# Decoder block on one core: cross attention in groups of 128 query rows of one batch, four heads per step, with the softmax division moved to the output

## The diff under test

`attend` is written anew, and everything in the old one for relative scores, unused here, goes. A group is now 128 query rows of one batch, and a step (a quad) takes the four heads of one chunk of 128 features: four score products of 32 partitions each, at four row positions of TensorE, into four PSUM banks. Queries, keys and values of a whole batch are loaded at once, double buffered. The probabilities are not scaled: the exponentials are transposed as they are, ScalarE copies two of a quad's four transposed tiles out of PSUM and VectorE the other two. Once in a group of four quads the 16 columns of inverse sums are taken together, spread over the output's layout with 16 small products against the identity, copied, and multiplied with the output as it leaves PSUM. Scores run two quads ahead. The loops over units are unrolled in the program. The zeroed query buffer and its memset on GpSimd go.

```diff
--- before.py
+++ after.py
@@ -192,14 +192,6 @@
-BATCHES_AT_ONCE = 2
-ROWS = 64
...
@@ -210,484 +202,6 @@
-def attend(nc, stage, q_t, k_t, v, out_t, rel=None, beside=None):
...
@@ -1314,6 +828,256 @@
+QUAD_RING = 4
+TURNED_RING = 3
+def attend(nc, stage, q_t, k_t, v, out_t, beside=None):
+    batches = q_t.shape[0]
+    groups = batches * ROW_BLOCKS
+    quads = groups * CHUNKS
+    lead = 2
+    with ExitStack() as ctx:
+        mem = Memory(nc, ctx, f"{stage}_attend")
+        ident = mem.sbuf("ident", [P, P])
+        queries = [mem.sbuf(f"queries{n}", [P, CHUNKS, SEQ]) for n in range(2)]
+        keys = [mem.sbuf(f"keys{n}", [P, CHUNKS, SEQ]) for n in range(2)]
+        values = [mem.sbuf(f"values{n}", [P, TOK_TILES, D_MODEL]) for n in range(2)]
+        probs = [mem.sbuf(f"probs{n}", [P, HEADS_PER_CHUNK, SEQ]) for n in range(QUAD_RING)]
+        probs_t = [mem.sbuf(f"probs_t{n}", [P, HEADS_PER_CHUNK, TOK_TILES, BLOCK_ROWS]) for n in range(TURNED_RING)]
+        low = mem.sbuf("low", [P, QUAD_RING, HEADS_PER_CHUNK])
+        total = mem.sbuf("total", [P, 2, CHUNKS * HEADS_PER_CHUNK])
+        inverse = mem.sbuf("inverse", [P, CHUNKS * HEADS_PER_CHUNK])
+        out = [mem.sbuf(f"out{n}", [P, CHUNKS, BLOCK_ROWS]) for n in range(2)]
+        ps_scores = mem.psum("ps_scores", [P, HEADS_PER_CHUNK, SEQ])
+        ps_turned = mem.psum("ps_turned", [P, 2, TOK_TILES, BLOCK_ROWS])
+        ps_out = mem.psum("ps_out", [P, CHUNKS, BLOCK_ROWS])
+        ps_spread = mem.psum("ps_spread", [P, CHUNKS, BLOCK_ROWS])
...
+        block = ctx.enter_context(nc.Block())
+        @block.sync
+        def _(sp):
+            def load(batch):
+                if batch >= 2:
+                    for g in range(HEADS_PER_CHUNK):
+                        sp.wait_ge(scored[g], CHUNKS * ROW_BLOCKS * (batch - 1))
+                sp.dma_start(queries[batch % 2][:, :, :],
+                             by_partition(q_t, batch * (D_MODEL * SEQ), [[SEQ, P], [P * SEQ, CHUNKS], [1, SEQ]])
+                             ).then_inc(queries_in[batch % 2], 16)
+                sp.dma_start(keys[batch % 2][:, :, :],
+                             by_partition(k_t, batch * (D_MODEL * SEQ), [[SEQ, P], [P * SEQ, CHUNKS], [1, SEQ]])
+                             ).then_inc(keys_in[batch % 2], 16)
+                if batch >= 2:
+                    sp.wait_ge(values_summed, CHUNKS * ROW_BLOCKS * (batch - 1))
+                sp.dma_start(values[batch % 2][:, :, :],
+                             by_partition(v, batch * (D_MODEL * SEQ),
+                                          [[D_MODEL, P], [P * D_MODEL, TOK_TILES], [1, D_MODEL]])
+                             ).then_inc(values_in[batch % 2], 16)
+            def store(group):
+                sp.wait_ge(out_ready, group + 1)
+                sp.dma_start(by_partition(out_t, group // ROW_BLOCKS * (D_MODEL * SEQ)
+                                          + group % ROW_BLOCKS * BLOCK_ROWS,
+                                          [[SEQ, P], [P * SEQ, CHUNKS], [1, BLOCK_ROWS]]),
+                             out[group % 2][:, :, :]).then_inc(out_stored[group % 2], 16)
+            load(0)
+            for group in range(groups):
+                if group % ROW_BLOCKS == 0 and group // ROW_BLOCKS + 1 < batches:
+                    load(group // ROW_BLOCKS + 1)
+                store(group)
+            for n in range(2):
+                sp.wait_ge(out_stored[n], 16 * groups // 2)
+        @block.gpsimd
+        def _(pool):
+            identity_matrix(pool, nc, ident, ident_zeroed, ident_ready)
+            if beside:
+                beside(pool)
+        @block.tensor
+        def _(pe):
+            def scores(quad):
+                group, chunk = quad // CHUNKS, quad % CHUNKS
+                batch, row_block = group // ROW_BLOCKS, group % ROW_BLOCKS
+                if row_block == 0 and chunk == 0:
+                    pe.wait_ge(queries_in[batch % 2], 16 * (batch // 2 + 1))
+                    pe.wait_ge(keys_in[batch % 2], 16 * (batch // 2 + 1))
+                for g in range(HEADS_PER_CHUNK):
+                    if quad > 0:
+                        pe.wait_ge(scores_read[g], quad)
+                    nc.tensor.matmul(ps_scores[:, g, :],
+                                     queries[batch % 2][D_HEAD * g:D_HEAD * (g + 1), chunk,
+                                                        row_block * BLOCK_ROWS:(row_block + 1) * BLOCK_ROWS],
+                                     keys[batch % 2][D_HEAD * g:D_HEAD * (g + 1), chunk, :],
+                                     start=True, stop=True).then_inc(scored[g], 1)
+            def transpose(quad, g):
+                pe.wait_ge(exps, HEADS_PER_CHUNK * quad + g + 1)
+                if g % 2 == 0 and (quad > 0 or g > 0):
+                    pe.wait_ge(turned_copied_act, 2 * quad + g // 2)
+                if g % 2 == 1 and (quad > 0 or g > 1):
+                    pe.wait_ge(turned_copied_dve, 2 * quad + g // 2)
+                for t in range(TOK_TILES):
+                    last = nc.tensor.transpose(ps_turned[:, g % 2, t, :],
+                                               probs[quad % QUAD_RING][:, g, t * P:(t + 1) * P], ident[:, :])
+                last.then_inc(turned, 1)
+            def values_product(quad):
+                group, chunk = quad // CHUNKS, quad % CHUNKS
+                batch = group // ROW_BLOCKS
+                if chunk == 0 and group % ROW_BLOCKS == 0:
+                    pe.wait_ge(values_in[batch % 2], 16 * (batch // 2 + 1))
+                if chunk == 0 and group > 0:
+                    pe.wait_ge(out_ready, group)
+                pe.wait_ge(turned_copied_act, 2 * quad + 2)
+                pe.wait_ge(turned_copied_dve, 2 * quad + 2)
+                for t in range(TOK_TILES):
+                    for g in range(HEADS_PER_CHUNK):
+                        first = chunk * P + g * D_HEAD
+                        last = nc.tensor.matmul(ps_out[D_HEAD * g:D_HEAD * (g + 1), chunk, :],
+                                                values[batch % 2][:, t, first:first + D_HEAD],
+                                                probs_t[quad % TURNED_RING][:, g, t, :],
+                                                start=(t == 0), stop=(t == TOK_TILES - 1), skip_group_check=True)
+                last.then_inc(values_summed, 1)
+            def spread_inverse(group):
+                pe.wait_ge(inverted, group + 1)
+                if group > 0:
+                    pe.wait_ge(spread_copied, group)
+                for chunk in range(CHUNKS):
+                    for g in range(HEADS_PER_CHUNK):
+                        head = HEADS_PER_CHUNK * chunk + g
+                        last = nc.tensor.matmul(ps_spread[D_HEAD * g:D_HEAD * (g + 1), chunk, :],
+                                                inverse[:, head:head + 1].to_broadcast([P, D_HEAD]), ident[:, :],
+                                                start=True, stop=True, skip_group_check=True)
+                last.then_inc(spread, 1)
+            pe.wait_ge(ident_ready, 1)
+            for quad in range(lead):
+                scores(quad)
+            for quad in range(quads):
+                if quad + lead < quads:
+                    scores(quad + lead)
+                transpose(quad, 0)
+                transpose(quad, 1)
+                if quad > 0:
+                    values_product(quad - 1)
+                transpose(quad, 2)
+                transpose(quad, 3)
+                if quad % CHUNKS == CHUNKS - 1:
+                    spread_inverse(quad // CHUNKS)
+            values_product(quads - 1)
+        @block.scalar
+        def _(act):
+            def exponential(quad, g):
+                act.wait_ge(scores_read[g], quad + 1)
+                head = HEADS_PER_CHUNK * (quad % CHUNKS) + g
+                nc.scalar.activation(probs[quad % QUAD_RING][:, g, :], probs[quad % QUAD_RING][:, g, :], ACT.Exp,
+                                     bias=low[:, quad % QUAD_RING, g:g + 1], scale=-1.0,
+                                     accum_out=total[:, quad // CHUNKS % 2, head:head + 1]).then_inc(exps, 1)
+            def copy_turned(quad, g):
+                if quad >= TURNED_RING:
+                    act.wait_ge(values_summed, quad - TURNED_RING + 1)
+                act.wait_ge(turned, HEADS_PER_CHUNK * quad + g + 1)
+                nc.scalar.activation(probs_t[quad % TURNED_RING][:, g, :, :], ps_turned[:, g % 2, :, :],
+                                     ACT.Copy).then_inc(turned_copied_act, 1)
+            for quad in range(lead):
+                for g in range(HEADS_PER_CHUNK):
+                    exponential(quad, g)
+            for quad in range(quads):
+                issued = quad + lead
+                if issued < quads:
+                    exponential(issued, 0)
+                copy_turned(quad, 0)
+                if issued < quads:
+                    exponential(issued, 1)
+                copy_turned(quad, 2)
```

(75 more changed lines are left out.)

395 lines of the change are left out of this document (removed).

## The program it belongs to

```python
q = split_heads(x @ Wq + bq)          # 8 x 16 heads x 512 x 32
k = split_heads(context @ Wk + bk)
v = split_heads(context @ Wv + bv)
scale = 1.0 / np.sqrt(D_HEAD)
scores = jnp.einsum('bhqd,bhkd->bhqk', q, k) * scale
attn = jax.nn.softmax(scores, axis=-1)
out = jnp.einsum('bhqk,bhkd->bhqd', attn, v)
out = out.transpose(0, 2, 1, 3).reshape(B, S, D_EMBED)
return out @ Wo + bo
```

## Where the time went without the edit

| What | Value |
| --- | --- |
| Time, median of 3 runs (lowest to highest) | 4640.59 us (4639.61 to 4650.42) |
| The profiled execution: its own time / its span | 4648.29 us / 4646.7 us |
| Busy over the span: PE, DVE, ACT, POOL | 3827.9, 2087.4, 1754.5, 1148.4 us |
| First `attend`: first exponential to issue of the last store | 2058.51 to 2543.75 us |
| Second `attend`: first exponential to issue of the last store | 2817.90 to 3303.57 us |
| Second `attend`, stretch 2980 to 3180 us: PE, DVE, ACT busy; granted clock | 178.17, 142.95, 139.08 us; 0.97 |
| First `attend`, stretch 2280 to 2500 us: PE, DVE, ACT busy; granted clock | 195.15, 158.04, 153.07 us; 0.97 |
| Self attention, stretch 950 to 1300 us: PE, DVE, ACT busy; granted clock | 324.50, 191.17, 197.18 us; 1.00 |
| Quad step inside a unit of the self attention: starts of L1268 on DVE | 1067.21, 1071.54, ... 1085.16, 1089.48 us |

### Its profile

The page is one execution under the profiler, slowest core; times in us unless marked ns, Lnnn a source line. Parts: engine busy times, 40 slices in busy tenths (PEclk is TensorE's granted clock), DMA queues, the critical chain, the costliest instruction groups (busy, mean ns, idle before and its releaser), DMA issues. The chain is left out here.

```text
span 4646.7 us, 106380 instructions
## 1 busy us (share of the span) xinstructions
PE 3827.9 (82%) x40848; PEld 2326.4 (50%) x40848; DVE 2087.4 (45%) x4704; ACT 1754.5 (38%) x3620; POOL 1148.4 (25%) x1328
## 2 busy tenths in 40 slices
PE   8999899899999769979898767989874996996613
PEld 3333377677777434435454334545443774774301
DVE  0444455555555230027676366767535221222613
ACT  1333355555555111127676115767311221221100
POOL 0000000000000110000000106770102776776774
PEclk9999899999999989989999878999986998997856
DMA  5999955555554353420101432120352553555522
GB/s 169 363 386 392 372 187 212 220 220 220 211 193 170 134 199 138 149 95 18 52 18 35 167 145 84 54 90 20 100 219 65 146 148 103 157 162 157 182 88 97
DMA packets 429820, 736.32 MB, mean 158 GB/s; under 512 B 170960, under 2 KB 255088, under 8 KB 392176
## 3 DMA queue, kind: packets, MB, share of 16 engines
q1 hardware_dynamic: 280688, 560.33, 33.8%
q10 hardware_dynamic: 106752, 104.88, 6.6%
q0 software_dynamic: 42112, 67.18, 4.7%
HBM read 405.07 MB, written 327.16 MB: 158 GB/s over the span
## 5 line engine op out<-in xcount | busy, mean ns | idle before, releaser
L430 PE MATMUL cross_attend_ps_scores<-cross_attend_keys,cross_attend_queries 128*128 128x512 f32 x1024 | 543.0, 625 | 97.7 <-DMA cross_attend_queries<-q_t 97.7
L1911 POOL DMA_INDIRECT rows_in<-dispatch_tokens,dispatch_places x512 | 496.1, 969 | 161.4 <-issue 155.1
L1955 POOL DMA_INDIRECT gather_rows<-rows_out,gather_places x512 | 493.9, 965 | 152.6 <-issue 143.3
L543 ACT ACTIVATE cross_attend_probs<-cross_attend_probs,cross_attend_low 128x512 f32<-128x512 f32 x512 | 365.7, 714 | 332.6 <-DVE cross_attend_probs L623 331.4
L1268 DVE CUSTOM_DVE_ANT_0 self_attend_probs<-self_attend_ps_scores,self_attend_probs 128x512 f32<-128x512 f32 x512 | 330.6, 686 | 282.2 <-PE self_attend_ps_scores L1082 247.0
L623 DVE TENSOR_SCALAR_CACHE_REDUCE cross_attend_probs<-cross_attend_ps_scores 128x512 f32<-128x512 f32 x512 | 353.3, 690 | 222.8 <-PE cross_attend_ps_scores L430 221.1
L1204 ACT ACTIVATE self_attend_probs<-self_attend_probs,self_attend_low 128x512 f32<-128x512 f32 x512 | 364.4, 714 | 93.8 <-DVE self_attend_low L1268 93.8
L439 PEld LDWEIGHTS cross_attend_ps_turned<-cross_attend_ident,cross_attend_probs 128*128 128x128 f32 x2048 | 240.5, 141 | 281.3 <-issue 169.2
L2132 ACT ACTIVATE group_experts_middle<-group_experts_ps_middle 128x512 f32<-128x512 f32 x320 | 173.7, 595 | 500.4 <-PE group_experts_ps_middle L2085 497.6
L637 DVE COPY cross_attend_probs_t<-cross_attend_ps_turned 128x512 f32<-128x512 f32 x512 | 346.2, 676 | 32.6 <-PE cross_attend_ps_turned L439 32.6
L548 ACT ACTIVATE cross_attend_probs<-cross_attend_probs,cross_attend_inverse 128x512 f32<-128x512 f32 x512 | 359.0, 707 | 0.0
(11 more groups left out here) (182 smaller groups left out, 5182.9 us busy)
## 6 DMA issues: line engine op xcount, KB each, us to landing
relative_scores<-self_project_staging SPq DMA_DIRECT2D x128, 1024.0 KB, 8.4
self_attend_probs<-relative_scores SPq DMA_DIRECT2D x128, 1024.0 KB
self_attend_shifted_v<-in_relative_v SPq DMA_DIRECT2D x16, 2096.0 KB
rows_in<-route_zeros SPq DMA_DIRECT2D x2, 10240.0 KB
group_experts_rows<-rows_in SPq DMA_DIRECT2D x160, 128.0 KB
rows_out<-group_experts_result ACTq DMA_DIRECT2D x160, 128.0 KB
gathered<-gather_rows POOLq DMA_DIRECT2D x32, 512.0 KB
mixture_pair<-gathered SPq DMA_DIRECT2D x8, 2048.0 KB, 9.4
```

The source lines that it names most:

```text
L430: nc.tensor.matmul(ps_scores[:, tile % 2, :], queries[:, tile, :, :], keys[:, tile // (TILES // 2), tile // 2 % CHUNKS, :], start=True, st ...
L543: nc.scalar.activation(probs[:, tile, :], probs[:, tile, :], ACT.Exp, bias=low[:, tile:tile + 1], scale=-1.0, accum_out=total[:, tile:tile ...
L1911: pool.indirect_dma_start(out=rows_in, out_offset=bass.IndirectOffsetOnAxis(ap=places[half][:, n, part:part + 1], axis=0), in_=tokens[half ...
L1955: pool.indirect_dma_start(out=rows[half][:, n, part * SUB:(part + 1) * SUB], out_offset=None, in_=rows_out, in_offset=bass.IndirectOffsetO ...
```

## Expected

TensorE was taken to bound both cross attentions; 180 us less in the first half plus 155 us in the second, which ends with the dispatch, gave 4640 - 335 = 4305 us, range 4270 to 4360 us.

## Measured

The kernel now needs 7.2% less time.

The kernel takes 4310.75 us (median of 4 runs, 4308.11 to 4320.43) against 4645.51 us for the kernel before in the same comparison: the ratio is 0.9284, with a 95% interval of 0.9263 to 0.9304, so 7.2% faster. The forecast was 4305 us. The profiled execution has a span of 4308.8 us, 337.9 us less than the 4646.7 us before.

A forecast was written before the change was run, and what follows sets the result against it.

The forecast's parts named there:

- The bound: Both cross attentions before the change: TensorE bounds them, busy 178 of 200 us, with VectorE and ScalarE some 140.
- The step: Cross attention quad, priced from the self attention's 40 quads: 4.66 us in all, estimated at 4.7 us.
- The half: Each cross attention half: 64 quads and about 5 us of ends, 305 us instead of 485; first half saves 180 us.
- The dispatch: Second cross attention block: ends with GpSimd's indirect transfers near 3150 us instead of 3305, so 155 us less.
- the price of a full score product: Old cross attention scores: 75 tiles cost 81.1 us, 1.08 us each.
- a serial version: Cross attention, four 32-partition products one after another: quad 7.9 us, 64 quads 505 us, kernel about 4680 us; slower 0.02.

## Afterwards

### Why the prediction was right, and where a term of it was not

The main cause: TensorE bounds the cross attention, and the change lets four score products of 32 partitions run side by side at four row positions, 1.07 us for four instead of 3.43 us. With the scores alone contracted over 128 partitions again the new kernel took 4517.28 us instead of 4310.75, which is 206 us of the 335. At the same rows, with the same small products, it took 4742.4 us. There the four products took 3.63 us at the full clock, one after another, and the clock fell besides. So it is the four different positions that pay, not the smaller product. In the first block, where nothing else sets the end, the overlap is 114.5 us of the 182.6; in the second, 30 us of it are hidden behind the dispatch.

The Trainium skill has this under "TensorE: Matmul & The Clock Gate", section "Measured speedup vs the span model": a measured speedup of 3.07 is given there for four row tiles of 32 partitions and 512 columns. The runs here come out a little above it: 3.63 / 1.07 = 3.4 against the same small products one after another, and 3.43 / 1.07 = 3.2 against full ones.

**The bound.** The forecast said that TensorE bounds the old stage, because it was busy 178 of 200 us with the other engines near 140. That held: leaving ScalarE's scaling pass out of the old kernel took 61 us of 157 off that engine in a stretch of 220 us and only 23 us off the whole kernel.

**The step.** The forecast took a quad's time as the sum of TensorE's busy times for one quad of the self attention, which already had such steps: 4.66 us, rounded up to 4.7. Measured: 4.75 us. The kinds of work and their durations were right to within 3 ns, but that the sum came so near is in part luck. It left out every wait, though the self attention's own rows have 17.1 + 4.4 us of them in 40 quads, and it added up durations that reach into the next kind's. By the starts of the products in the new kernel's trace, with the waits taken off, a quad takes 1.07 + 1.02 + 1.09 + 0.99 us and 1.01 / 4 us of spreading, 4.42 us in all. The other 0.33 us are waits: 0.2 us for ScalarE's copy and some 0.15 us for VectorE within the score products.

**The half.** From the first exponential to the last store 305 us were forecast. In the first half the first exponential starts at 2049.0 us, the last product ends at 2360.5 us and the last store is issued at 2361.3 us, so it took 312 us. Of the 7 us missed, 3 are the 64 steps of 4.75 instead of 4.7 us, and the rest lies at the ends. Luck made them good at the start, for which the forecast had no term: the first exponential comes 10.9 us after the block begins and not 20.1 us. The old block clears its query buffer first and then waits for strips of 64 columns, so that its first product starts 17.3 us after the block begins (2055.7); the new one's starts after 8.1 us (2046.2), when the keys of the batch have come. This is read from the two traces; no run undid it. The block is 182.6 us shorter; 180 were forecast.

**The dispatch.** The forecast said that the second block would end with GpSimd's transfers near 3150 us on the old scale, some 353 us after its start, and not with the attention, so that it saves 155 us and not 180. It saved 154.5 and takes 356.0 us. The block ended 9.8 us after the last transfer's instruction where some 5 us were forecast, and the first transfer came 2 us earlier in the block than before. Without the dispatch the kernel took 4284.58 us, 26 us less, and the second block 325.5 us. A program that beforehand is through 160 us early can become the end of its block; it is read from the first and last issue of its transfers, not from a chain of waits, where it doesn't stand.

**What was mis-sized: the price of a full score product.** The forecast took 1.08 us a tile, from 81.1 us of busy time for 75 tiles, and from it that a serial version would take 7.9 us a quad and 4680 us in all, slower than before. Measured: 6.67 us a quad, 4517.28 us, 2.8% faster than before. So the new structure gains 129 us without any overlap of the products, which the forecast hadn't seen at all; it came out right because it took its total from the step of the other stage and never needed the split. The old rows had the better price too, by their starts: in the lines below, the two instructions of a full product take 0.96 and 0.86 us to the start of the next kind. Where these 129 us lie can be read in the old trace. The steady steps of the old kernel cost what that version's cost; on TensorE, from the timeline:

```profile
2242.34 1.12 PE L430 MATMUL cross_attend_ps_scores<-cross_attend_keys,cross_attend_queries 128*128 128x512 f32 x2
2243.30 0.60 PE L439 MATMUL cross_attend_ps_turned<-cross_attend_ident,cross_attend_probs 128*128 128x128 f32 x4
2243.74 1.02 PE L430 MATMUL cross_attend_ps_scores<-cross_attend_keys,cross_attend_queries 128*128 128x512 f32 x2
2244.60 0.60 PE L439 MATMUL cross_attend_ps_turned<-cross_attend_ident,cross_attend_probs 128*128 128x128 f32 x4
2245.13 0.65 PE L453 MATMUL cross_attend_ps_out<-cross_attend_probs_t,cross_attend_values 128*32 128x64 f32 x32
2245.71 1.12 PE L430 MATMUL cross_attend_ps_scores<-cross_attend_keys,cross_attend_queries 128*128 128x512 f32 x2
```

Two tiles take 2245.71 - 2242.34 = 3.37 us, four 6.74 us, against 6.67. But a half of 64 such steps would be 431 us, and it took 485 from the first exponential to the last store. The rest lies at the end of each unit of 64 rows, sixteen in a half, and at the change of batches, where the keys and queries had a single buffer. The view of waits gives TensorE 15.8 us for scaled tiles, 12.5 us for VectorE's copies and 12.4 us for the load, 40.7 us in all. Two of the unit's waits, and the load's:

```profile
2201.62 0.66 PE L439 MATMUL cross_attend_ps_turned<-cross_attend_ident,cross_attend_probs 128*128 128x128 f32 x4 [0.66 <-ACT cross_attend_probs L548]
...
2204.24 0.65 PE L453 MATMUL cross_attend_ps_out<-cross_attend_probs_t,cross_attend_values 128*32 128x64 f32 x32 [0.78 <-DVE cross_attend_probs_t L637]
```

```profile
2305.65 4.50 PE L430 MATMUL cross_attend_ps_scores<-cross_attend_keys,cross_attend_queries 128*128 128x512 f32 x6 [12.39 <-DMA cross_attend_queries<-q_t]
```

That these ends (54 us a half) and the 9 us at the start of the block make up most of the 68 us by which the block with full products is shorter than before (509.0 - 440.9) is read from the traces. Only the waits for scaled tiles were undone by a run: with the scaling pass left out of the old kernel they are gone, and the first block is 14 us shorter. The 13 us between 40.7 and 54 are not assigned.

**The moved division.** The forecast had no term for it and did not say whether the gain needs it. It is worth 23 us on the old kernel and 121 us on the new one, where ScalarE with the pass put back is busy 219.67 of 220 us and a quad takes 5.87 us instead of 4.75. Once TensorE's scores are cheap, the pass would be the next bound. So the parts have no fixed shares of the 335 us, though 206 for the overlap and 121 for the division, each undone alone, come near it together: what the division is worth depends on whether TensorE's scores are cheap.

### What to carry to other kernels

Price a restructured stage by a stage of the same kernel that already works that way, step by step from its rows, rather than by the old stage minus what goes. Take the pitch from start to start, with its waits, and not a sum of busy times, which came near here because an error of 0.24 us (overlap counted as time) and one of 0.33 us (waits left out) nearly cancelled. Price what runs beside it as well: its first and last issue give the floor of the block. And take the cost of one product from starts in a full pipeline, not from a group's busy time, which was 1.08 us where back to back it is 0.86.

### What the runs showed of the hardware

In the version with all score products at the same 32 partitions TensorE was not idle from 2060 to 2560 us, and still its clock was taken down again and again: in stretches of 20 us the granted clock was 0.59 to 1.00, so between the levels of 1.2 and 2.4 GHz, and from 2080 to 2300 us 0.83 on the mean. From the windows of its first block:

```profile
2120.00:2140.00 20.00, 20.00 (x190) 12.45 (x190) 12.40 (x31) 11.31 (x29) 0.00 (x0) 0.91 0.05 14
2140.00:2160.00 20.00, 20.00 (x143) 12.36 (x142) 7.53 (x20) 8.13 (x20) 0.00 (x0) 0.66 0.00 1
...
2240.00:2260.00 20.00, 20.00 (x191) 11.70 (x184) 12.01 (x31) 11.74 (x30) 0.00 (x0) 1.00 0.01 2
```

With the same count and order of products over 128 partitions, just as busy from 2080 to 2460 us, it stayed at 1.00. What the engine did before each fall is the same mix as at other times: runs of products that fill 32 of 128 rows, then transposes and value products. In the trace a group of eight transposes takes 1.97 us there and 1.09 us at the full clock.

The Trainium skill says, under "TensorE: Matmul & The Clock Gate", section "What's actually happening", that the clock follows how busy the engine was. By that alone it would have stayed up here. The measurement differs, and decides: 220.00 of 220 us busy, and 0.83. This is one profile of one version, and why the clock falls stays open.
